# Four edits to a two-group transformer block on one core: the order inside a convolution, where small matmuls stand, and how router coefficients are turned

## The chip, the cores and the metric

The kernel runs on one core of a Trainium2 chip. A core has a matrix engine (TensorE, PE in the profile; PEld is its weight load), a vector engine (VectorE, DVE), a scalar engine (ScalarE, ACT), GpSimd (POOL) and a queue that here issues every transfer (SyncE, SP). Each engine runs its own list of instructions in order; they meet at semaphores. The metric is the time of one execution on the device in microseconds (us); the median of several runs counts.

## What is computed

For 32 samples of 32 channels by 512 positions:

```python
# stage 1: a convolution whose kernels depend on the sample, a masked dense layer, a residual
att   = softmax(gelu(gelu(cond @ W0 + b0) @ W1 + b1) @ W2 + b2)      # (32, 8)
c     = einsum('boi,bih->boh', att-weighted kernels, x) + att @ bias_k
attn  = einsum('ds,td->st', w1, w2) * sparse_mask                    # (512, 512)
x     = x + gelu(einsum('bds,st->bdt', c, attn) + b2)
# stage 2: a grouped convolution (9 taps, 4 groups), a dense layer with routed low-rank parts, a residual
z     = conv1d(x, weight, groups=4, pad=4) + (cond @ c_weight.T)[:, :, None] + bias[None, :, None]
q     = z.mean(axis=1) @ Wq.T
coeffs= softmax(q @ lora_keys.T / sqrt(128))                         # (32, 8)
out   = x + z @ W_org.T + einsum('be,bser,ero->bso', coeffs, z @ lora_down, lora_up)
```

All is float32. Large products are done in three matmuls: each operand is split into a rounded high part and a low rest, and high x high, low x high and high x low are summed.

## The kernel before, in words

The samples are worked in two groups of 16 (g = 0 and 1); the channels and samples of a group are the 512 columns of a matmul, and the 512 positions stand in four chunks of 128 partitions. The order of every engine's work is written out by hand, as one list for each engine, and waits on semaphores tie the lists together.

TensorE's list is: warm-up (L842); the product of w1 and w2 (s, L845 to L897), with the small matmuls of the conditioning between them, among them the context (L865 to L868, one matmul for each group, each of two passes); cond(0), the first convolution of group 0 (L902); y of group 0 (L903 to L923); cond(1) and half of y of group 1 (L924, L925); conv(0), the second convolution of group 0 (L929); the rest of y of group 1 (L930, L931); h, the low-rank products, for group 0 (L932 to L948) with the folded keys (L939 to L942) and the router's scores (L946) between them; base (L950 to L954); conv(1) (L956); delta of group 0 (L960); and then h, router scores, base and delta of group 1 (L963 to L986).

Between y and conv the rows are regrouped through memory. VectorE adds the gelu to x (`residual`, L500), SP stores each of the four chunks (`spill`, L231) and loads it back in another layout (`regroup`, L239 to L242): a main part, and an edge part with the neighbours of each stretch. ScalarE rounds the main part for each of four channel groups (`hi_of_main`, L361), VectorE copies the edge part (`second_edge`, L518) and subtracts (`lo_of_edge`, L522, and `lo_of_main`, L528).

conv(g) (L770 to L789) has five matmuls for each of the four channel groups: two with the rounded main part (L779, L780), one with the copied edges (L784; its weights carry the low edge weights and the context), one with the edges' high and low parts (L786), one with the main rest (L789).

The folded keys are the product of the query weights and the router's keys. Their weights, wq, are loaded (L284) into the upper half of x's buffer, which is free once cond(1) is done; ScalarE copies the product out of PSUM (L443). The router's scores of a group use them with the sums of z.

The router's coefficients are 16 rows of 128 numbers on VectorE (L555). They are needed as 128 rows of 16. `coef_on_rows` (L811) turns them with a matmul in the midst of base, VectorE copies the result (L560), and `scale_h` (L567) multiplies h by it. `lo_of_h` (L572) takes h's rest, for which delta waits.

The context is computed with the embeddings spread in a zeroed tile `emb_rep` (L580, L588), so that the result lands on the partitions of the context's rows; VectorE adds a bias (L597) and splits it (L636, L638), and ScalarE writes it into the edge weights (L412).

SP's list starts with loads in the order of L249 to L269, and goes on with the spills and regroups of group 0, x of group 1 for the residual (L282), wq (L284), the up weights (L287), then group 1 and the stores.

Of the kernel before, what the change touches and what calls it, by code (L numbers as in the profile page):

```python
# [11 lines left out]
P = 128  # L12
# [3 lines left out]
Q = L // P  # L16
# [38 lines left out]
def adaln_attn_ffn(nc, x, x_t, small, const, bias_k, kernels_k, attn_w1, attn_w2t, mask, wq, conv_w, edge_w,  # L55
                   ffn_w, lora_down, lora_up, out):
    with ExitStack() as ctx:
        def sb(name, shape, dt=F32):
            return ctx.enter_context(nc.sbuf_tensor(name, shape, dt))

        def sem(name):
            return ctx.enter_context(nc.semaphore(name))
# [3 lines left out]
        ones = sb("ones", [P, P])  # L66
        ones_r = sb("ones_r", [P, P], F32R)
        table_dummy = sb("table_dummy", [1, 3])
# [30 lines left out]
        emb_rep = sb("emb_rep", [P, NG, P])  # L99
# [22 lines left out]
        coef = sb("coef", [P, E, RC])  # L122
        coef_rows = sb("coef_rows", [P, BG])
# [9 lines left out]
        wq_sb = h32[:, 0, :]  # L133
# [32 lines left out]
        ctx_ps = bank[7][:, 0:NG * C]  # L166
        keys_ps = bank[4][:, 0:Q * E]
        router_ps, coef_ps = bank[7][0:BG, 0:E], bank[7][:, 64:64 + BG]
# [9 lines left out]
        ones_ok, ones_r_ok, zeros_ok, emb_ok = sem("ones_ok"), sem("ones_r_ok"), sem("zeros_ok"), sem("emb_ok")  # L178
# [20 lines left out]
        coef_ok, coef_mm, coef_rows_ok = sem("coef_ok"), sem("coef_mm"), sem("coef_rows_ok")  # L199
# [13 lines left out]
        def _(sp):  # L213
# [45 lines left out]
            load_mask(1)  # L259
            sp.dma_start(conv_raw[:, 0, :], conv_w).then_inc(conv_in, 16)  # L260
# [20 lines left out]

            load_x1(1)  # L282
            sp.wait_ge(cond_mm, 2 * Q)
            sp.dma_start(wq_sb, wq).then_inc(wq_in, 16)  # L284
# [23 lines left out]
        @block.gpsimd  # L308
        def _(pool):
            nc.gpsimd.memset(ones[:, :], 1.0).then_inc(ones_ok, 1)  # L310
            nc.gpsimd.memset(ones_r[:, :].bitcast(F32), 1.0).then_inc(ones_r_ok, 1)

        @block.scalar
        def _(act):
# [90 lines left out]
            hi_of_cond(0, 3)  # L405
            act.wait_ge(conv_in, 32)
# [11 lines left out]
            act.wait_ge(ctx_step, 3)  # L418
# [23 lines left out]
            act.wait_ge(keys_mm, 1)  # L442
            nc.scalar.copy(folded_keys[:, :, :], keys_ps.rearrange("p (q e) -> p q e", q=Q)).then_inc(keys_ok, 1)  # L443
# [13 lines left out]
        def _(dve):  # L457
# [100 lines left out]
            def coef_to_rows(g):  # L558
                dve.wait_ge(coef_mm, g + 1)
                nc.vector.tensor_copy(coef_rows[:, :], coef_ps).then_inc(coef_rows_ok, 1)  # L560
                dve.wait_ge(coef_rows_ok, g + 1)

            def scale_h(g, j):
                dve.wait_ge(h_mm, g * Q + j + 1)
                if g and j == 0:
                    dve.wait_ge(h_hi, Q)
                nc.vector.tensor_tensor(h32[:, j, :].rearrange("p (o b) -> p o b", b=BG), h_ps[j][:, :].rearrange("p (o b) -> p o b", b=BG),  # L567
                                        coef_rows[:, :].unsqueeze(1).broadcast_to([P, C, BG]), ALU.mult).then_inc(h_ok, 1)
# [11 lines left out]
            nc.vector.memset(emb_rep[:, :, :], 0.0).then_inc(zeros_ok, 1)  # L580
# [5 lines left out]
            for v in range(2):  # L586
                at = 2 * ER + v * ER
                nc.vector.tensor_copy(emb_rep[:, :, at:at + BG], part("emb_t").rearrange("p (g b) -> p g b", g=NG)).then_inc(emb_ok, 1)  # L588
# [8 lines left out]
            nc.vector.tensor_tensor(ctx32[:, :, :], ctx_ps.rearrange("p (g o) -> p g o", g=NG),  # L597
                                    part("ctx_bias").unsqueeze(1).broadcast_to([P, NG, C]), ALU.add).then_inc(ctx_step, 1)
# [36 lines left out]
            dve.wait_ge(ctx_step, 1)  # L635
            nc.vector.tensor_copy(ctx_hi[:, :, :], ctx32[:, :, :]).then_inc(ctx_step, 1)  # L636
            dve.wait_ge(ctx_step, 2)
            nc.vector.tensor_tensor(ctx_lo[:, :, :], ctx32[:, :, :], ctx_hi[:, :, :].bitcast(F32), ALU.subtract).then_inc(ctx_step, 1)  # L638
# [72 lines left out]
        def _(pe):  # L711
            def keep_warm(n):
                for _ in range(n):
                    pe.matmul(s_ps[0][:, 0:P], ones[:, :], ones[:, :], start=True, stop=True)  # L714
# [55 lines left out]
            def conv(g):  # L770
                def dst(grp):
                    return z_ps[g][grp][:, :].rearrange("p (m b) -> p m b", b=BG)

                def cols(grp):
                    return slice(grp * P, (grp + 1) * P)

                for grp in range(GROUPS):
                    pe.wait_ge(main_hi_ok, g * GROUPS + grp + 1)
                    pe.matmul(dst(grp), conv_hi[:, 0, cols(grp)], conv_cols(main_hi, grp), start=True, stop=False)  # L779
                    pe.matmul(dst(grp), conv_lo[:, cols(grp)], conv_cols(main_hi, grp), start=False, stop=False)  # L780
                pe.wait_ge(edge2_ok, g + 1)
# [33 lines left out]
            def base(g, c):  # L815
                cols = slice(c * P, (c + 1) * P)
                for q in range(Q):
                    if c == 0 and q == 2:
                        coef_on_rows(g)
                    mm = three(out_ps[c][:, :], ffn_hi[:, q, cols], ffn_lo[:, q, cols], z_hi_sb[:, q, :], z_lo_sb[:, q, :], q == 0, False)  # L820
                mm.then_inc(base_mm, 1)
# [77 lines left out]
            pe.wait_ge(ones_r_ok, 1)  # L899
            pe.wait_ge(zeros_ok, 3)  # L900
            pe.wait_ge(ctx_step, 1)
            cond(0)  # L902
            pe.wait_ge(s_masked, Q)  # L903
# [46 lines left out]
            base(0, 0)  # L950
            base(0, 1)
            base(0, 2)
            pe.wait_ge(coef_rows_ok, 1)
            base(0, 3)  # L954
# [19 lines left out]
            base(1, 0)  # L974
            base(1, 1)
            base(1, 2)
            pe.wait_ge(coef_rows_ok, 2)
# [121 lines left out]
```

## Time and profile before

| what | value |
|---|---|
| time, median of 3 runs | 132.76 us (132.33 to 132.94) |
| the profiled execution, its own time | 132.11 us |
| its span, first to last instruction | 130.3 us |
| TensorE busy | 125.6 us (96%), 624 matmul passes |
| VectorE busy | 89.7 us (69%) |
| ScalarE busy | 51.9 us (40%) |
| granted TensorE clock, mean | 1.000 |
| TensorE's waits that are listed | 1.0 us at L714 (start), 1.0 us at L779 |

Busy is the time in which an engine has an instruction under way. Matmuls are pipelined, so that one is listed as running until it has drained while the next has long begun; the distance from start to start tells what each costs. In a timeline a row has the start, the length, the engine, the line, the operation with output and inputs, the shapes, a count where several rows are merged, and in brackets how long the engine had stood still before it and what ended that. Tiles that share a buffer go by one name there: w_hi in the convolution is the regrouped rows.

### The profile page before, as it was taken

How to read it: one execution, taken by the hardware profiler on the slowest of the kernel's cores; microseconds unless marked ns; L12 is line 12 of the kernel's file. 1: busy time of each engine (PE TensorE's matmuls, PEld its weight loads, DVE VectorE, ACT ScalarE, POOL GpSimd, SP SyncE). 2: the span in 40 equal slices, each digit the busy share in tenths (PEclk: the TensorE clock that was granted, in tenths of full speed). 3: DMA queues.
4: the chain of work that ended last, by engine and by line, in shares of the span. 5: the costliest groups of instructions: out<-in, count | busy, mean ns of one | idle time of the engine just before them, and what ended most of it. 6: DMA issues, size and time to landing. Idle time of an engine off the chain costs nothing.

```text
span 130.3 us, 1653 instructions
## 1 busy us (share of the span) xinstructions
PE 125.6 (96%) x624; PEld 104.6 (80%) x624; DVE 89.7 (69%) x144; ACT 51.9 (40%) x89; POOL 0.5 (0%) x6
## 2 busy tenths in 40 slices
PE   6999999999999699999999999999999999999992
PEld 6887889888998378888788887888887888898891
DVE  4568999979998949999689994799902019302231
ACT  4299119998655663772505930240001007000000
POOL 1000000000000000000000000000000000000000
PEclk9999999999999999999999999999999999999999
DMA  3999999917799970062995000000260000000232
GB/s 131 314 376 337 415 429 393 420 68 162 182 264 226 382 317 0 0 141 61 251 226 126 0 0 0 0 0 0 83 244 0 0 0 0 0 0 5 87 145 90
DMA packets 14424, 19.14 MB, mean 147 GB/s; under 512 B 9137, under 2 KB 9809, under 8 KB 13521
## 3 DMA queue, kind: packets, MB, share of 16 engines
q1 hardware_dynamic: 14416, 19.04, 46.1%
q8 instruction: 5, 0.08, 0.3%
q14 instruction: 3, 0.02, 0.0%
HBM read 14.84 MB, written 4.19 MB: 146 GB/s over the span
## 4 chain that ended last, share of the span: by engine, by line
PE 69%; DVE 17%; DMA 6%; ACT 4%; issue 2%; POOL 0%; DVEq 0%; ACTq 0%; POOLq 0%
PE bank L721 13%; PE bank L722 13%; PE bank L723 13%; PE bank L802 6%; PE bank L803 6%; PE bank L808 6%; DMA x_sb<-spilled 4%; PE bank L714 3%; PE bank L717 2%; DMA spilled<-x 2%; DVE x L500 2%; DVE s_lo L490 2%; DVE cond_lo_sb L494 2%; DVE mix_rows L472 2%; PE bank L779 2%
## 5 line engine op out<-in xcount | busy, mean ns | idle before, releaser
L721 PE MATMUL bank<-z_hi_sb,ffn_hi 128*128 128x512 f32 (+1 forms) x36 | 13.4, 372 | 0.0
L723 PE MATMUL bank<-z_lo_sb,ffn_hi 128*128 128x512 f32 (+1 forms) x36 | 13.2, 367 | 0.0
L722 PE MATMUL bank<-s_hi,cond_lo_sb 128*128 128x512 f32 (+1 forms) x36 | 13.2, 366 | 0.0
L722 PE MATMUL bank<-z_hi_sb,ffn_lo 128*128 128x512 f32 (+1 forms) x36 | 13.2, 366 | 0.0
L721 PE MATMUL bank<-s_hi,cond_hi_sb 128*128 128x512 f32 (+1 forms) x36 | 13.2, 366 | 0.0
L723 PE MATMUL bank<-s_lo,cond_hi_sb 128*128 128x512 f32 (+1 forms) x36 | 13.2, 366 | 0.0
L802 PE MATMUL bank<-z_hi_sb,down_hi 128*128 128x512 f32 x32 | 12.8, 401 | 0.0
L576 DVE TENSOR_TENSOR x<-bank,x 128x512 f32<-128x512 f32 x7 | 4.6, 686 | 11.7 <-PE bank L723 11.5
L803 PE MATMUL bank<-z_hi_sb,down_lo 128*128 128x512 f32 x32 | 12.5, 390 | 0.0
L533 DVE STREAM_TRANSPOSE mask_sb<-bank 128x512 f32<-128x512 f32 x8 | 8.0, 1068 | 4.5 <-PE bank L789 4.5
L367 ACT CAST z_hi_sb<-mask_sb 128x512 fp32r<-128x512 f32 x8 | 5.0, 620 | 12.2 <-DVE mask_sb L533 12.2
L808 PE MATMUL bank<-z_lo_sb,down_hi 128*128 128x512 f32 x32 | 8.4, 390 | 0.0
L723 PEld LDWEIGHTS bank<-z_lo_sb,ffn_hi 128*128 128x128 f32 x36 | 6.8, 189 | 1.1
L721 PEld LDWEIGHTS bank<-s_hi,cond_hi_sb 128*128 128x128 f32 x36 | 6.8, 189 | 1.1
L722 PEld LDWEIGHTS bank<-s_hi,cond_lo_sb 128*128 128x128 f32 x36 | 6.8, 189 | 1.1
L723 PEld LDWEIGHTS bank<-s_lo,cond_hi_sb 128*128 128x128 f32 x36 | 6.8, 189 | 1.1
L722 PEld LDWEIGHTS bank<-z_hi_sb,ffn_lo 128*128 128x128 f32 x36 | 6.8, 189 | 1.1
L721 PEld LDWEIGHTS bank<-z_hi_sb,ffn_hi 128*128 128x128 f32 x36 | 6.8, 189 | 1.1
L738 PEld LDWEIGHTS bank<-mix,x_sb 128*128 128x128 f32 x64 | 7.5, 192 | 0.2
L379 ACT CAST s_hi<-x_sb 128x512 fp32r<-128x512 f32 x8 | 4.6, 617 | 7.4 <-DVE x_sb L567 7.4
L738 PE MATMUL bank<-mix,x_sb 128*128 128x128 f32 x64 | 7.5, 275 | 0.0
L545 DVE TENSOR_REDUCE zsum<-mask_sb 128x64 f32<-128x2048 f32 x2 | 7.2, 3620 | 0.0
(128 smaller groups left out, 250.2 us busy)
## 6 DMA issues: line engine op xcount, KB each, us to landing
x_sb<-in_x SPq DMA_DIRECT2D x8, 256.0 KB, 7.6
x<-in_x_t SPq DMA_DIRECT2D x2, 1024.0 KB, 7.8
spilled<-x SPq DMA_DIRECT2D x8, 256.0 KB, 3.2
x_sb<-spilled SPq DMA_DIRECT2D x8, 256.0 KB, 5.0
out<-x SPq DMA_DIRECT2D x7, 256.0 KB, 2.3
w_raw<-in_attn_w SPq DMA_DIRECT2D x4, 256.0 KB, 4.3
w_raw<-in_attn_w2t SPq DMA_DIRECT2D x4, 256.0 KB, 4.5
mask_sb<-in_mask SPq DMA_DIRECT2D x2, 512.0 KB, 7.0
```

What stands on the lines that cost most here:

```text
L367: nc.scalar.copy(own_cols(z_hi_sb, grp), own_cols(z32, grp)).then_inc(z_hi, 1)
L379: nc.scalar.copy(h_hi_sb[:, j, :], h32[:, j, :]).then_inc(h_hi, 1)
L533: nc.vector.transpose(z32.rearrange("p q (o g b) -> p g b q o", o=PG, g=GROUPS)[:, grp], z_ps[g][grp][:, :].rearrange("p (m b) -> p b m", ...
L545: nc.vector.tensor_reduce(zsum[:, :, :], z32.rearrange("p q (o b) -> p q b o", b=BG), AX.X, ALU.add).then_inc(zsum_ok, 1)
L576: nc.vector.tensor_tensor(x1[:, g, c, :], out_ps[c][:, :], x1[:, g, c, :], ALU.add).then_inc(out_ok, 1)
L721: pe.matmul(dst, lhs_hi, rhs_hi, start=first, stop=False)
L722: pe.matmul(dst, lhs_lo, rhs_hi, start=False, stop=False)
L723: return pe.matmul(dst, lhs_hi, rhs_lo, start=False, stop=last)
L738: mm = pe.matmul(dst, x_sb[:, t, q * P:(q + 1) * P], mix[:, t], start=False, stop=u == TG - 1)
L802: pe.matmul(h_ps[j][:, :], down_hi[:, q, cols], z_hi_sb[:, q, :], start=q == 0, stop=False)
L803: pe.matmul(h_ps[j][:, :], down_lo[:, q, cols], z_hi_sb[:, q, :], start=False, stop=False)
L808: mm = pe.matmul(h_ps[j][:, :], down_hi[:, q, cols], z_lo_sb[:, q, :], start=False, stop=q == Q - 1)
```

## The change

Four edits.

1. In conv(g) the matmul with the copied edges comes first for all four channel groups and opens the accumulation; the main part follows.
2. wq is loaded ahead of the convolution's weights, into a part of x1 that is loaded later; the folded keys are computed on TensorE right behind cond(0), in bank 1 of PSUM in place of bank 4; ScalarE copies them behind its copies of cond of group 0. SP waits for them ahead of loading x of group 1, and TensorE waits for the copy ahead of the third chunk of y.
3. The context of both groups comes from one matmul: group 1's embeddings stand in columns 0 to 63 of `emb_rep`, group 0's in columns 64 to 127. VectorE fills it with four copies in place of two and adds the bias in two instructions of 64 partitions in place of one of 128.
4. The router's coefficients are turned by four 32x32 transposes on VectorE; the matmul and the copy go, and TensorE waits for the coefficients themselves before the last base chunk (for the PSUM bank of the scores). `coef` has 32 rows in place of 128.

One memset of ones on GpSimd also goes: the two tiles of ones become one.

```diff
-        ctx_ps = bank[7][:, 0:NG * C]
-        keys_ps = bank[4][:, 0:Q * E]
-        router_ps, coef_ps = bank[7][0:BG, 0:E], bank[7][:, 64:64 + BG]
+        ctx_ps = bank[7][:, 0:C]
+        keys_ps = bank[1][:, 0:Q * E]
+        router_ps = bank[7][0:BG, 0:E]
-        wq_sb = h32[:, 0, :]
+        wq_sb = x1[:, 1, 0, :]
@@ SP
             load_mask(1)
+            sp.dma_start(wq_sb, wq).then_inc(wq_in, 16)
             sp.dma_start(conv_raw[:, 0, :], conv_w).then_inc(conv_in, 16)
...
+            sp.wait_ge(keys_mm, 1)
             load_x1(1)
-            sp.wait_ge(cond_mm, 2 * Q)
-            sp.dma_start(wq_sb, wq).then_inc(wq_in, 16)
@@ ScalarE
             hi_of_cond(0, 3)
+            act.wait_ge(keys_mm, 1)
+            nc.scalar.copy(folded_keys[:, :, :], keys_ps.rearrange("p (q e) -> p q e", q=Q)).then_inc(keys_ok, 1)
...
             load_table(ACT.Exp, 2)
-            act.wait_ge(keys_mm, 1)
-            nc.scalar.copy(folded_keys[:, :, :], keys_ps.rearrange("p (q e) -> p q e", q=Q)).then_inc(keys_ok, 1)
@@ VectorE
             def coef_to_rows(g):
-                dve.wait_ge(coef_mm, g + 1)
-                nc.vector.tensor_copy(coef_rows[:, :], coef_ps).then_inc(coef_rows_ok, 1)
-                dve.wait_ge(coef_rows_ok, g + 1)
+                dve.wait_ge(coef_ok, g + 1)
+                for v in range(P // B):
+                    nc.vector.transpose(coef_rows[v * B:(v + 1) * B, :],
+                                        coef[:, :, :].rearrange("b e r -> b (e r)")[:, v * B:(v + 1) * B]).then_inc(coef_rows_ok, 1)
+                dve.wait_ge(coef_rows_ok, (g + 1) * (P // B))
...
-            for v in range(2):
-                at = 2 * ER + v * ER
-                nc.vector.tensor_copy(emb_rep[:, :, at:at + BG], part("emb_t").rearrange("p (g b) -> p g b", g=NG)).then_inc(emb_ok, 1)
+            for g in range(NG):
+                for v in range(2):
+                    at = (NG - 1 - g) * 2 * ER + v * ER
+                    nc.vector.tensor_copy(emb_rep[:, at:at + BG], part("emb_t")[:, g * BG:(g + 1) * BG]).then_inc(emb_ok, 1)
...
-            nc.vector.tensor_tensor(ctx32[:, :, :], ctx_ps.rearrange("p (g o) -> p g o", g=NG),
-                                    part("ctx_bias").unsqueeze(1).broadcast_to([P, NG, C]), ALU.add).then_inc(ctx_step, 1)
+            for g in range(NG):
+                first = (NG - 1 - g) * 2 * ER
+                nc.vector.tensor_tensor(ctx32[2 * ER:P, g, :], ctx_ps[first:first + 2 * ER, :], part("ctx_bias", first + 2 * ER, first),
+                                        ALU.add).then_inc(ctx_step, 1)
@@ TensorE, conv(g)
+                pe.wait_ge(edge2_ok, g + 1)
+                for grp in range(GROUPS):
+                    pe.matmul(dst(grp), edge_w2[:, g, grp].rearrange("p s o -> p (s o)"), conv_cols(edge2, grp),
+                              start=True, stop=False)
                 for grp in range(GROUPS):
                     pe.wait_ge(main_hi_ok, g * GROUPS + grp + 1)
-                    pe.matmul(dst(grp), conv_hi[:, 0, cols(grp)], conv_cols(main_hi, grp), start=True, stop=False)
+                    pe.matmul(dst(grp), conv_hi[:, 0, cols(grp)], conv_cols(main_hi, grp), start=False, stop=False)
                     pe.matmul(dst(grp), conv_lo[:, cols(grp)], conv_cols(main_hi, grp), start=False, stop=False)
-                pe.wait_ge(edge2_ok, g + 1)
                 pe.wait_ge(edge_lo_ok, g + 1)
                 for grp in range(GROUPS):
-                    pe.matmul(dst(grp), edge_w2[:, g, grp].rearrange("p s o -> p (s o)"), conv_cols(edge2, grp),
-                              start=False, stop=False)
                     pe.matmul(dst(grp), conv_hi[:, 1, cols(grp)], conv_cols(edge, grp), start=False, stop=False)
@@ TensorE
-            def coef_on_rows(g):
-                pe.wait_ge(coef_ok, g + 1)
-                pe.matmul(coef_ps, coef[:, :, :].rearrange("b e r -> b (e r)"), cpart("eye")[:, 0:BG], start=True, stop=True).then_inc(coef_mm, 1)
...
-                    pe.wait_ge(emb_ok, 2)
-                    for g in range(NG):
-                        mm = pe.matmul(ctx_ps[:, g * C:(g + 1) * C], emb_rep[:, g, :], part("ctx_w_t"), start=True, stop=True)
-                    mm.then_inc(ctx_mm, 1)
+                    pe.wait_ge(emb_ok, 4)
+                    pe.matmul(ctx_ps, emb_rep[:, :], part("ctx_w_t"), start=True, stop=True).then_inc(ctx_mm, 1)
...
             cond(0)
+            pe.wait_ge(s_masked, 2)
+            pe.wait_ge(wq_in, 16)
+            for q in range(Q):
+                mm = pe.matmul(keys_ps[:, q * E:(q + 1) * E], wq_sb[:, q * P:(q + 1) * P], part("keys_t"), start=True, stop=True)
+            mm.then_inc(keys_mm, 1)
             pe.wait_ge(s_masked, Q)
...
             for n, c in enumerate(CHUNKS):
+                if n == 2:
+                    pe.wait_ge(keys_ok, 1)
...
-            pe.wait_ge(wq_in, 16)
-            for q in range(Q):
-                mm = pe.matmul(keys_ps[:, q * E:(q + 1) * E], wq_sb[:, q * P:(q + 1) * P], part("keys_t"), start=True, stop=True)
-            mm.then_inc(keys_mm, 1)
...
-            base(0, 2)
-            pe.wait_ge(coef_rows_ok, 1)
-            base(0, 3)
+            base(2)
+            pe.wait_ge(coef_ok, 1)
+            base(3)
```

## Rows read from the trace of the kernel before

**Rows 1.** The head of the page: busy us (share of the span) xinstructions

```profile
span 130.3 us, 1653 instructions
...
PE 125.6 (96%) x624; PEld 104.6 (80%) x624; DVE 89.7 (69%) x144; ACT 51.9 (40%) x89; POOL 0.5 (0%) x6
```

**Rows 2.** The waits of TensorE: us in total, times, longest us

```profile
...
PE bank L779 <- ACT w_hi L361: 1.0, 1, 1.0
```

**Rows 3.** The timeline of TensorE from cond(0) to y of group 0

```profile
18.49 3.73 PE L738 MATMUL bank<-mix,x_sb 128*128 128x128 f32 x32
21.98 2.10 PE L742 MATMUL bank<-cond_hi_sb,s_hi 128*128 128x512 f32 x8
...
25.75 1.98 PE L742 MATMUL bank<-cond_lo_sb,s_hi 128*128 128x512 f32 x8
```

**Rows 4.** The timeline of TensorE where conv(0) begins

```profile
42.06 1.07 PE L742 MATMUL bank<-cond_lo_sb,s_hi 128*128 128x512 f32 x4
44.11 0.48 PE L779 MATMUL bank<-w_hi,conv_hi 128*128 128x512 f32 x1 [0.98 <-ACT w_hi L361]
44.43 0.41 PE L780 MATMUL bank<-w_hi,conv_lo 128*128 128x512 f32 x1
44.68 0.41 PE L779 MATMUL bank<-w_hi,conv_hi 128*128 128x512 f32 x1
```

**Rows 5.** The timeline of VectorE, the edge copy of group 0

```profile
40.24 1.21 DVE L518 CAST w_lo<-mask_sb 64x2048 fp32r<-64x2048 f32 x1
```

**Rows 6.** The timeline of TensorE around the folded keys

```profile
60.02 0.95 PE L941 MATMUL bank<-small_sb,x_sb 128*128 128x8 f32 x8
60.82 0.49 PE L802 MATMUL bank<-z_hi_sb,down_hi 128*128 128x512 f32 x1
61.15 0.40 PE L803 MATMUL bank<-z_hi_sb,down_lo 128*128 128x512 f32 x1
```

**Rows 7.** The timeline of SP's queue, the issue of the convolution's weights

```profile
9.21 0.68 SPq L260 DMA_DIRECT2D conv_raw<-in_conv_w  x1
```

**Rows 8.** Transfers: issues, KB each, median us from issue to landing

```profile
w_raw<-in_ffn_w SPq DMA_DIRECT2D x1, 1024.0 KB, 11.9
...
conv_raw<-in_conv_w SPq DMA_DIRECT2D x1, 256.0 KB, 7.4
```

**Rows 9.** The timeline of ScalarE before the gelus of group 0

```profile
22.12 1.08 ACT L334 CAST cond_hi_sb<-bank 128x512 fp32r<-128x512 f32 x2
...
26.44 1.13 ACT L412 CAST edge_w<-ctx_hi 32x512 fp32r<-32x512 f32 x2 [0.27 <-DVE ctx_lo L638]
27.60 1.27 ACT L343 ACTIVATE s<-bank,small_sb 128x512 f32<-128x512 f32 x2
```

**Rows 10.** The timeline of TensorE around the context

```profile
8.65 0.63 PE L867 MATMUL bank<-small_sb,emb_rep 128*128 128x32 f32 x4
9.12 0.71 PE L717 MATMUL bank<-w_hi 128*128 128x512 f32 x2
```

**Rows 11.** The timeline of VectorE, the mix of group 0

```profile
17.55 0.69 DVE L474 TENSOR_TENSOR mix<-mix_rows,const_sb 128x512 f32<-128x512 f32 x1
```

**Rows 12.** The timeline of TensorE around the turned coefficients of group 0

```profile
68.29 0.29 PE L813 MATMUL bank<-const_sb,coef 128*128 128x16 f32 x2
68.43 0.48 PE L721 MATMUL bank<-z_hi_sb,ffn_hi 128*128 128x512 f32 x1
68.74 0.40 PE L722 MATMUL bank<-z_hi_sb,ffn_lo 128*128 128x512 f32 x1
```

**Rows 13.** The timeline of VectorE: a transpose, the coefficients' copy, lo_of_h

```profile
50.99 1.07 DVE L533 STREAM_TRANSPOSE mask_sb<-bank 128x512 f32<-128x512 f32 x1
...
68.61 0.17 DVE L560 COPY coef_rows<-bank 128x16 f32<-128x16 f32 x1 [0.83 <-PE bank L813]
...
77.19 2.49 DVE L572 TENSOR_TENSOR s_lo<-x_sb,s_hi 128x512 fp32r<-128x512 f32 x4
```

**Rows 14.** The timeline of TensorE, the first delta of group 0

```profile
82.86 0.40 PE L721 MATMUL bank<-s_hi,cond_hi_sb 128*128 128x512 f32 x1
```

More of the change, by code:

```diff
@@ L65, in adaln_attn_ffn @@
         const_sb = sb("const_sb", [P, CONST_N])
-        ones = sb("ones", [P, P])
         ones_r = sb("ones_r", [P, P], F32R)
+        ones = ones_r[:, :].bitcast(F32)
         table_dummy = sb("table_dummy", [1, 3])
@@ L98, in adaln_attn_ffn @@
         mix_rows = sb("mix_rows", [P, TG, C])
-        emb_rep = sb("emb_rep", [P, NG, P])
+        emb_rep = sb("emb_rep", [P, P])
         ctx32 = sb("ctx32", [P, NG, C])
@@ L121, in adaln_attn_ffn @@
         router_inv = sb("router_inv", [BG, 1])
-        coef = sb("coef", [P, E, RC])
-        coef_rows = sb("coef_rows", [P, BG])
+        coef = sb("coef", [B, E, RC])
+        coef_rows = sb("coef_rows", [P, B])
         down_raw, ffn_raw, up_raw = w1_raw, w2_raw, w1_raw
@@ L177, in adaln_attn_ffn @@
         down_in, ffn_in, up_in = sem("down_in"), sem("ffn_in"), sem("up_in")
-        ones_ok, ones_r_ok, zeros_ok, emb_ok = sem("ones_ok"), sem("ones_r_ok"), sem("zeros_ok"), sem("emb_ok")
+        ones_ok, zeros_ok, emb_ok = sem("ones_ok"), sem("zeros_ok"), sem("emb_ok")
         w1_hi_ok, w1_lo_ok, w2_hi_ok, w2_lo_ok = sem("w1_hi_ok"), sem("w1_lo_ok"), sem("w2_hi_ok"), sem("w2_lo_ok")
@@ L198, in adaln_attn_ffn @@
         zsum_ok, router_mm, router_step, router_exp_ok = sem("zsum_ok"), sem("router_mm"), sem("router_step"), sem("router_exp_ok")
-        coef_ok, coef_mm, coef_rows_ok = sem("coef_ok"), sem("coef_mm"), sem("coef_rows_ok")
+        coef_ok, coef_rows_ok = sem("coef_ok"), sem("coef_rows_ok")
         h_mm, h_ok, h_hi, h_lo = sem("h_mm"), sem("h_ok"), sem("h_hi"), sem("h_lo")
@@ L309, in _ @@
         def _(pool):
-            nc.gpsimd.memset(ones[:, :], 1.0).then_inc(ones_ok, 1)
-            nc.gpsimd.memset(ones_r[:, :].bitcast(F32), 1.0).then_inc(ones_r_ok, 1)
+            nc.gpsimd.memset(ones, 1.0).then_inc(ones_ok, 1)
         @block.scalar
@@ L417, in _ @@
                            cpart("onehot", P, 2 * ER).unsqueeze(1).broadcast_to([P - 2 * ER, M * GROUPS, BG])).then_inc(onehot_ok, 1)
-            act.wait_ge(ctx_step, 3)
+            act.wait_ge(ctx_step, 4)
             context_weights(slice(2 * ER, 3 * ER), ctx_hi)
@@ L567, in scale_h @@
                 nc.vector.tensor_tensor(h32[:, j, :].rearrange("p (o b) -> p o b", b=BG), h_ps[j][:, :].rearrange("p (o b) -> p o b", b=BG),
-                                        coef_rows[:, :].unsqueeze(1).broadcast_to([P, C, BG]), ALU.mult).then_inc(h_ok, 1)
+                                        coef_rows[:, 0:BG].unsqueeze(1).broadcast_to([P, C, BG]), ALU.mult).then_inc(h_ok, 1)
             def lo_of_h(g, j):
@@ L579, in _ @@
             nc.vector.memset(bias_rhs[2 * B:P].bitcast(F32), 0.0).then_inc(zeros_ok, 1)
-            nc.vector.memset(emb_rep[:, :, :], 0.0).then_inc(zeros_ok, 1)
+            nc.vector.memset(emb_rep[:, :], 0.0).then_inc(zeros_ok, 1)
             dve.wait_ge(w2_in[0], 16)
@@ L634, in _ @@
                 lo_of_cond(0, q)
-            dve.wait_ge(ctx_step, 1)
-            nc.vector.tensor_copy(ctx_hi[:, :, :], ctx32[:, :, :]).then_inc(ctx_step, 1)
             dve.wait_ge(ctx_step, 2)
-            nc.vector.tensor_tensor(ctx_lo[:, :, :], ctx32[:, :, :], ctx_hi[:, :, :].bitcast(F32), ALU.subtract).then_inc(ctx_step, 1)
+            nc.vector.tensor_copy(ctx_hi[2 * ER:P], ctx32[2 * ER:P]).then_inc(ctx_step, 1)
+            dve.wait_ge(ctx_step, 3)
+            nc.vector.tensor_tensor(ctx_lo[2 * ER:P], ctx32[2 * ER:P], ctx_hi[2 * ER:P].bitcast(F32), ALU.subtract).then_inc(ctx_step, 1)
             dve.wait_ge(s_lo_ok, Q)
@@ L713, in keep_warm @@
                 for _ in range(n):
-                    pe.matmul(s_ps[0][:, 0:P], ones[:, :], ones[:, :], start=True, stop=True)
+                    pe.matmul(s_ps[0][:, 0:P], ones, ones, start=True, stop=True)
             def s_kind(lhs, rhs, d, q):
@@ L809, in h_lo_terms, with base @@
                 mm.then_inc(h_mm, 1)
-            def coef_on_rows(g):
-                pe.wait_ge(coef_ok, g + 1)
-                pe.matmul(coef_ps, coef[:, :, :].rearrange("b e r -> b (e r)"), cpart("eye")[:, 0:BG], start=True, stop=True).then_inc(coef_mm, 1)
-            def base(g, c):
+            def base(c):
                 cols = slice(c * P, (c + 1) * P)
                 for q in range(Q):
-                    if c == 0 and q == 2:
-                        coef_on_rows(g)
                     mm = three(out_ps[c][:, :], ffn_hi[:, q, cols], ffn_lo[:, q, cols], z_hi_sb[:, q, :], z_lo_sb[:, q, :], q == 0, False)
@@ L897, in _ @@
                 s_kind(w1_hi, w2_lo, 3, q).then_inc(s_mm, 1)
-            pe.wait_ge(ones_r_ok, 1)
             pe.wait_ge(zeros_ok, 3)
-            pe.wait_ge(ctx_step, 1)
+            pe.wait_ge(ctx_step, 2)
             cond(0)
+            pe.wait_ge(s_masked, 2)
[3 more added lines that the diff above has]
+            mm.then_inc(keys_mm, 1)
             pe.wait_ge(s_masked, Q)
@@ L949, in _ @@
             pe.wait_ge(ffn_ok, Q)
-            base(0, 0)
-            base(0, 1)
-            base(0, 2)
-            pe.wait_ge(coef_rows_ok, 1)
-            base(0, 3)
+            base(0)
+            base(1)
+            base(2)
+            pe.wait_ge(coef_ok, 1)
+            base(3)
             pe.wait_ge(h_ok, Q)
@@ L973, in _ @@
                 h_lo_terms(j)
[L974 to L977, printed above, removed]
+            base(0)
+            base(1)
+            base(2)
+            pe.wait_ge(coef_ok, 2)
             pe.wait_ge(h_ok, 2 * Q)
```

## The prediction

> **What bounds the kernel now.** I read the head of the page first: TensorE is busy for 125.6 of 130.3 us of span [rows 1]. A pipelined matmul counts as busy while it drains, so that share alone does not prove a bound; the order of the starts does. The waits of TensorE come second: behind the start-up there is one, 0.98 us at L779, the first matmul of the convolution of group 0, which waits for ScalarE's rounding of the regrouped rows [rows 2]. The timeline of TensorE comes third: everywhere else a 512-column matmul follows the one ahead by about 0.23 us, from eight in 1.98 us [rows 3] and four in 1.07 [rows 4]: (1.98 - 1.07) / 4 = 0.2275. So TensorE's queue is the path, and an instruction taken from it is worth its step in the sequence of starts, not its listed duration. VectorE, ScalarE and the transfers matter only where a wait of TensorE ends on them.
>
> **Convolution opened by its edge pass.** The four matmuls at L742 start at 42.06, so the last starts at 42.06 + 3 x 0.2275 = 42.74 and the next could start at 42.97. L779 starts at 44.11, 1.14 us later. Its successor comes 0.32 us behind it (44.43), where the step after that is 0.25 (44.68): 0.07 more for starting up again. The stall costs 1.21 us [rows 4]. The change puts four edge matmuls there, 4 x 0.25 = 1.0 us; they were run later anyway, so nothing is added. They need VectorE's edge copy, done at 40.24 + 1.21 = 41.45 [rows 5], not the regrouped main rows. The 1.21 us are gained in full if TensorE meets no wait before or behind the four. In group 1 the order costs nothing: no wait is listed there [rows 2].
>
> **Folded keys moved.** Taken out at L941: eight passes from 60.02 to 60.82, 0.80 us, and the matmul behind them needs 0.33 instead of 0.23 to the next (61.15): 0.90 us [rows 6]. Put in after cond(0), where y starts at 21.98 today. The eight cost 0.80 (their steps at 60 us) to 0.95; the nearest rows there, 32 passes of L738 from 18.49 to 21.98, step by 0.109, that is 8 x 0.109 = 0.87. I take 0.85. The start-up behind small matmuls is paid there already: the eight L742 from 21.98 take 2.10 against 1.98 [rows 3]. So the move by itself is worth 0.90 - 0.85 = 0.05 us; its place matters, since it stands ahead of the stall.
>
> Its DMA takes the place of conv_w in SP's queue, issued at 9.21 [rows 7]. That load landed 7.4 us after issue, so wq lands near 16.6; with the slowest landing of the table, 11.9 us, at 21.1 [rows 8]. Both come before keys start (21.9). The 0.25 MB go ahead of the conv weights, down, x1 and x, which land the time of one such load later; none ends a wait of TensorE today [rows 2]. SP's new wait ahead of load_x1(1) stands behind the last regroup of group 0, long after keys. The new wait of ScalarE for keys_mm stands behind its copies of cond, which end at 22.12 + 1.08 = 23.20; keys end near 22.9. The added copy takes some 0.2 us, and the 0.27 us for which ScalarE idles before 26.44 hide it [rows 9]. Without that cover the first gelu of group 0, and the spills behind it, slip by 0.2. The wait for keys_ok at the third chunk finds it done some 5 us before.
>
> **One context matmul.** Four passes become two: 9.12 - 8.65 = 0.47 us becomes 0.23, so 0.23 at most [rows 10]. It can't all arrive: cond(0) waits for the mix, which VectorE ends at 17.55 + 0.69 = 18.24 [rows 11], and L738 starts at 18.49 today [rows 3]. The 0.25 us between hold the signal too, and a start from a stall costs 0.07. Bounds 0 and 0.23; I take 0.10. VectorE's extra small instructions lie before it waits for ScalarE's exponentials.
>
> **Coefficients by transposes.** L813 starts at 68.29, where L721 would have; L722 starts at 68.74 instead of 68.29 + 0.23 = 68.52: 0.22 us, twice, 0.44 [rows 12]. VectorE loses its 0.83 us wait for TensorE and a copy of 0.17, and gains four transposes of 32x32. No such row exists here; the bounds are that copy, 0.17 (128x16), and L533, 1.07 (128x512), each [rows 13]. I take 0.2, near the first, as the block is 32 columns wide. Four are then 0.8, under the 1.0 they replace. At 1.07 they are 4.3 and end 3.3 us later than today. In group 1 only the old copy stands there; TensorE has no wait on it before the last base.
>
> **Sum.** 1.21 + 0.05 + 0.10 + 0.44 = 1.80 us. The profiled execution took 132.11 us with 130.3 of span, so 1.8 lie around it, untouched: 130.3. The median of the runs shown, 132.76, stands 0.65 above the profiled execution; 132.76 - 1.80 = 130.96. I predict **130.9 us**.
>
> **Does the chain behind the opening hold?** TensorE comes to the convolution 0.85 - 0.10 = 0.75 us later, at 43.72, and to the main rows at 44.72. The edge copy on VectorE moves at most with TensorE, to 42.2: no wait. The main rows hang on the gelus of group 0. The first gelu starts at 27.60 [rows 9]; its y is done at 25.75 + 3 x 0.2275 + 0.39 (one matmul, 1.98 - 7 x 0.2275) = 26.82, 27.57 when moved, so it does not slip. The second y moves to 28.5, where that gelu starts near 28.2: 0.3 us of slip, carried on through VectorE, spill and regroup. The main rows are then usable at 44.11 + 0.3 = 44.4, ahead of 44.72.
>
> **Rivals.**
> A. The opening fills nothing, as edge copy or main rows come too late, and the convolution goes on at 44.11 plus a slip of 0 to 0.75. For: the margin is 0.3 us and rests on transfers through memory. Against: the edges have 1.5 us. Then the gap still swallows the added keys, and what is left is 0.90 + 0.44 less the slip: 1.34 to 0.59, about 1.0: 131.7.
> B. The transposes are dear. coef_to_rows(0) is followed on VectorE by scale_h, the edges and main of group 1, and lo_of_h, which ends at 77.19 + 2.49 = 79.68 [rows 13]. The first delta matmul, at 82.86 [rows 14], waits for it and comes about 1.58 us earlier (1.80 less the second 0.22). The point is 1.0 + 1.58 = 2.6 us for four, or 0.65 each. At 1.07, stall 3.3 - 1.58 = 1.7 if VectorE starts no earlier, 0.7 if it gains the 1 us that its router step does: 132.6 to 131.7.
> The Trainium skill (VectorE: DVE Perf Modes, Two Vector instructions with no wait between them) has an instruction held until the earlier Vector instructions are finished when its output begins in another quadrant of 32 partitions than the last one written. The four outputs begin at 0, 32, 64 and 96, so by that rule nothing overlaps, which speaks for B; no row here shows such a chain. The same page of the Trainium skill (The three transpose paths) gives 311 ns for 128x128, so as an estimate four blocks cost at most 1.24 us: short of 2.6.
> C. Slower: wq arrives late. Then TensorE stands at keys, and ScalarE behind keys_mm, with the conv weights, context weights and gelus queued behind it, so the spills slip too. The price is landing less 21.9; it decides from 21.9 + 1.80 = 23.7. A landing at 25.0 gives 130.96 + 3.1 = 134.1. Against: it would have to be 15.8 us from issue, beyond 11.9.
> D. The freed time ends in another wait later, on VectorE, ScalarE or the regroup of group 1, and little is left: 132.5. For: all of them were timed against the later TensorE. Against: the delta wait has 82.86 - 79.68 = 3.2 us and needs 1.6.
>
> **How the numbers follow.** Forecast 0.68 (130.4 to 131.3, from keys at 0.80 to 0.95, context 0 to 0.23, and the spread of runs), A 0.13, B 0.06, C 0.04, D 0.09. The range 130.1 to 132.1 takes in the forecast and A and the better half of B. No change means within 0.5%, 0.66 us, which is about what a measurement of this kernel can tell. Faster: 0.68 + 0.13 + 0.03 of B = 0.84; same: 0.03 of B + 0.07 of D = 0.10; slower: C and 0.02 of D = 0.06.
>
> **What would show it.** No wait of TensorE at the convolution, and edge matmuls starting near 43.7. Eight small passes near 22, none near 59, with h terms back to back there. Base steps of 0.23 with nothing between, twice. Four VectorE transposes of about 0.2 us. A span near 128.5. The prediction is wrong if TensorE's waits list wq, main rows or h_lo, or if the passes at 22 cost over 1 us.

## The result and the profile after

The changed kernel takes 131.52 us (median of 7 runs, 130.96 to 132.14) against 132.72 for the kernel before on the same chip. The ratio is 0.9916 [0.9886, 0.9945]: 0.84% of 132.7 is 1.1 us gained, where the sum of the prediction had 1.80 and its range 130.1 to 132.1. The profiled execution took 130.96 us, 1.15 less than the one before. Some executions of either kernel are disturbed; the ratios leave those out, so a median here and there doesn't quite agree with its ratio.

The head of the page of the changed kernel, busy us with share of the span and instructions, beside [rows 1]:

```profile
span 129.2 us, 1647 instructions
...
PE 125.1 (97%) x618; PEld 104.0 (81%) x618; DVE 91.5 (71%) x153; ACT 52.1 (40%) x89; POOL 0.4 (0%) x5
```

The six passes that left TensorE's list are the two of the context and the four of the turned coefficients. VectorE has nine instructions more. TensorE's waits in the changed kernel, beside [rows 2]:

```profile
PE bank L720 <- POOL ones_r L310: 1.0, 1, 1.0
PE bank L789 <- ACT w_hi L360: 0.5, 1, 0.5
```

About half of the wait is left. It stands at the same place, the first main matmul of the convolution (now L789), and ends on the same thing, ScalarE's rounding of the regrouped rows. The timeline of TensorE there, changed kernel, beside [rows 4]:

```profile
43.77 1.14 PE L785 MATMUL bank<-w_lo,edge_w 128*128 128x512 f32 x4
45.38 0.51 PE L789 MATMUL bank<-w_hi,conv_hi 128*128 128x512 f32 x1 [0.47 <-ACT w_hi L360]
45.73 0.41 PE L790 MATMUL bank<-w_hi,conv_lo 128*128 128x512 f32 x1
45.97 0.43 PE L789 MATMUL bank<-w_hi,conv_hi 128*128 128x512 f32 x1
```

The edge passes fill the gap from 43.77 on, with nothing ahead of them to wait for. After four steps of 0.25 the main part could start at 44.77; it starts at 45.38, 0.61 later, and the step behind it is 0.35 in place of 0.25. The stall costs 0.71 us where it cost 1.21: of the gap, 0.50 is gained.

Why the rows come at 45.4 stands in the chain of waits, one line per step (start, length, what). First the kernel before, then the changed one:

```profile
35.54 2.87 DMA spilled<-x
38.43 4.90 DMA x_sb<-spilled
```

```profile
35.21 0.68 DVE x L499
35.91 2.90 DMA spilled<-x
38.83 5.86 DMA x_sb<-spilled
44.71 0.63 ACT w_hi L360
```

The last spill leaves 0.37 us later, and the last regroup starts 0.40 later, for which the forecast had 0.3. But that regroup, the same 256 KB, then takes 5.86 us in place of 4.90. ScalarE's rounding starts at 44.71; before, it started at

```profile
43.35 2.17 ACT L361 CAST w_hi<-x_sb 128x512 fp32r<-128x512 f32 x4 [1.41 <-DMA x_sb<-spilled]
```

That is 1.36 us later: 0.40 from the chain, 0.96 from the transfer. The other steps, changed kernel: in the timeline of TensorE and its weight loads, beside [rows 3, 6, 12],

```profile
18.31 1.86 PEld L744 LDWEIGHTS bank<-mix,x_sb 128*128 128x128 f32 x16 [0.25 <-DVE mix L473]
...
21.99 0.96 PE L904 MATMUL bank<-small_sb,x 128*128 128x8 f32 x8
22.80 0.48 PE L748 MATMUL bank<-cond_hi_sb,s_hi 128*128 128x512 f32 x1
...
68.13 0.39 PE L729 MATMUL bank<-z_lo_sb,ffn_hi 128*128 128x512 f32 x1
68.36 0.39 PE L727 MATMUL bank<-z_hi_sb,ffn_hi 128*128 128x512 f32 x1
68.58 0.39 PE L728 MATMUL bank<-z_hi_sb,ffn_lo 128*128 128x512 f32 x1
```

and in the timeline of VectorE, beside [rows 11, 13]:

```profile
17.57 0.69 DVE L473 TENSOR_TENSOR mix<-mix_rows,const_sb 128x512 f32<-128x512 f32 x1
...
67.59 0.90 DVE L561 STREAM_TRANSPOSE coef_rows<-coef 32x32 f32<-32x32 f32 x4
```

The keys run from 21.99 and y behind them starts at 22.80, a price of 0.81. The mix ends at 17.57 + 0.69 = 18.26, where it ended at 18.24, and TensorE's weight loads wait for it. The base steps of 0.23 run through where the coefficients' matmul stood. The four transposes are 0.90 us from the first to the end of the last.

### The profile page after: what moved, and what is told of

The parts are those of the page before. It is cut to its first block, busy times and chain, and to the rows that moved or that the text cites. A ratio compares the mean times of both kernels' runs of the same rounds, so it can differ in the third digit from the quotient of the medians.

```text
span 129.2 us, 1647 instructions
## 1 busy us (share of the span) xinstructions
PE 125.1 (97%) x618; PEld 104.0 (81%) x618; DVE 91.5 (71%) x153; ACT 52.1 (40%) x89; POOL 0.4 (0%) x5
## 4 chain that ended last, share of the span: by engine, by line
PE 84%; DMA 7%; DVE 4%; ACT 2%; issue 1%; POOLq 0%; DVEq 0%; ACTq 0%
PE bank L728 13%; PE bank L727 13%; PE bank L729 13%; PE bank L723 9%; PE bank L809 6%; PE bank L810 6%; PE bank L815 6%; DMA x_sb<-spilled 5%; PE bank L748 4%; PE bank L720 3%; PE bank L744 3%; DMA spilled<-x 2%; PE bank L789 2%; DVE x L499 2%; PE bank L793 2%; PE bank L790 2%
## 5 line engine op out<-in xcount | busy, mean ns | idle before, releaser
L370 ACT ACTIVATE router_exp<-bank,router_bias 16x8 f32<-16x8 f32 x2 | 0.5, 258 | 17.2 <-DVE router_bias L550 17.2
```

## The experiments

The question: where did 0.7 of the 1.80 us go, and why did a transfer of the same size take a microsecond more? First each edit alone, then the transfers around the last regroup, then one suspect by itself.

**Edge passes first, alone** (on the kernel before):

```diff
+                pe.wait_ge(edge2_ok, g + 1)
+                for grp in range(GROUPS):
+                    pe.matmul(dst(grp), edge_w2..., conv_cols(edge2, grp), start=True, stop=False)
                 for grp in range(GROUPS):
                     pe.wait_ge(main_hi_ok, g * GROUPS + grp + 1)
```

> The kernel before with the first edit alone. Both theories have TensorE come to the convolution of group 0 near 43.0 us and do the edge matmuls in the gap (1.0 us). Theory 'keys delay the rows' (the main rows of group 0 land later in the changed kernel because the folded keys stand ahead of y): here the main rows are rounded first at 43.4 us as before, TensorE's wait at them is below 0.2 us, gain 1.0 to 1.2 us. Rival 'transfers wander' (the regroup's last transfer takes 4.9 to 5.9 us by itself, whatever stands ahead): the first rounding comes anywhere from 43.3 to 44.4 us, and gain and spread follow it: 0.2 to 1.2 us.

Measured: 0.9924 [0.9895, 0.9953], 1.0 us: by itself this edit gains about as much as the whole change. Its trace is of its slowest execution (132.6 us, median 131.33), which is no faster than the kernel before: the last regroup takes 6.2 us there, the rounding starts at 44.79, later than either expectation had it, and TensorE still waits 1.1 us at the first main matmul.

**Keys moved, alone:**

```diff
+            sp.dma_start(wq_sb, wq).then_inc(wq_in, 16)
             sp.dma_start(conv_raw[:, 0, :], conv_w).then_inc(conv_in, 16)
...
+            sp.wait_ge(keys_mm, 1)
             load_x1(1)
```

> The kernel before with the second edit alone (folded keys behind cond(0), their weights loaded early). No edge matmuls fill the gap, so the convolution starts when the main rows are rounded. 'Keys delay the rows': the gelus and residuals of group 0 slip by 0.37 us as in the changed kernel and the last regroup takes 1 us longer, so the first rounding comes near 44.7; the 0.90 us won near 60 us pays for a convolution 1.36 us later: 0.4 us slower. Rival 'transfers wander': slip 0.37 alone on the average, 0.5 us faster.

Measured: 1.0065 [1.0039, 1.0091], 0.86 us slower, where 0.4 was expected if the keys delay the rows. TensorE's wait in this kernel:

```profile
PE bank L779 <- ACT w_hi L361: 2.0, 1, 2.0
```

and its chain of waits:

```profile
36.18 2.98 DMA spilled<-x
39.18 6.23 DMA x_sb<-spilled
```

TensorE should have used the gap for the keys. The wait instead grew to 2.0 us, since the regroup was issued 0.75 later and took 1.3 longer. An edit that trades 0.90 us at one place for 0.81 at another can't cost 0.86 by its own work; the regroup does it.

**Context alone**, the single matmul in place of two:

```diff
-                    for g in range(NG):
-                        mm = pe.matmul(ctx_ps[:, g * C:(g + 1) * C], emb_rep[:, g, :], part("ctx_w_t"), ...)
+                    pe.matmul(ctx_ps, emb_rep[:, :], part("ctx_w_t"), ...)
```

> The kernel before with the third edit alone (one context matmul). Theory 'the mix is the gate': TensorE comes 0.2 us earlier to cond(0), waits for the mix there, and the end does not move: 0.0 us. Rival, the term of the sum: 0.1 us faster, up to 0.23.

Measured: 1.0009 [0.9985, 1.0033]. Nothing was gained, as the mix on VectorE sets the start of cond(0): in this trace TensorE's weight loads for it wait 0.3 us for the mix.

**Transposes alone** (the two tiles of ones merged as well, for room):

```diff
-                nc.vector.tensor_copy(coef_rows[:, :], coef_ps).then_inc(coef_rows_ok, 1)
+                for v in range(P // B):
+                    nc.vector.transpose(coef_rows[v * B:(v + 1) * B, :], coef...[:, v * B:(v + 1) * B])...
```

> The kernel before with the fourth edit alone (with the two tiles of ones made one, for room). Two turning matmuls of 0.22 us go from a stretch where TensorE does not wait: 0.44 us faster. Rival: VectorE's transposes or an earlier base move a wait behind them, and the gain is below 0.2 us.

Measured: 0.996 [0.9933, 0.9987], 0.5 us (0.2 to 0.9) for a forecast of 0.44. The four parts sum to 1.0 - 0.86 - 0.1 + 0.5 = 0.5, the change gave 1.1: the parts meet in the same gap and don't add.

**x of group 1 held back** until the regroups have landed, on the changed kernel, on the kernel before, and on the keys' move alone:

```diff
+            sp.wait_ge(main_in, 64)
             load_x1(1)
```

> The changed kernel with x of group 1 (1 MB) loaded only when the main rows of group 0 have landed. Theory 'x competes': the last regroup takes 4.9 to 6.2 us from issue because the 1 MB issued right behind it shares the transfer engines; alone it takes 4.5 us or less, the main rows are rounded near 43.4 us, TensorE's wait at them goes, and the time falls by 0.7 us or more against the changed kernel (130.7 or less where the kernel before takes 132.5). Rival 'transfers wander': the last regroup still takes 5 to 6 us, the time stays near 131.4. If x then lands after 55 us, its residual is late and this shows as a wait of VectorE for the transfer.

> The kernel before with the same delay of x of group 1 (its wq behind it). 'x competes': its wait at the convolution (1.0 us in the profile, more in the median run) shrinks by the same 0.7 us or more: 131.8 or less. 'Transfers wander': no change, 132.5.

> The kernel before with the keys moved (second edit alone) and with x of group 1 delayed. Moving the keys alone cost 0.86 us where 0.90 less a slip of 0.4 us was to be won. Theory 'slip and competition': the keys bring the last regroup and x so together that they compete more (1.3 us on the average); with x delayed, moving the keys is 0.5 us faster than the kernel before with x delayed. Rival 'the keys' place itself': something else between y and the convolution is later by 1.3 us, and with x delayed the keys' move still costs 0.8 us.

Measured: 0.9871 [0.9837, 0.9904] on the changed kernel, 0.9993 [0.9965, 1.0021] on the kernel before, 0.9975 [0.9952, 0.9999] on the keys' move. With x held back the changed kernel has no wait left at the convolution and gains 1.7 us, next to the 1.80 of the sum. The last regroup took 5.2, 4.5 and 5.1 us. So the 1 MB of x that is issued 0.3 us behind it is a competitor, but not the whole difference: with x out of the way the landings still differ by 0.6 to 0.7 us. Two expectations were missed: the kernel before gained nothing where 0.7 us was expected (its landing is only 0.4 us shorter), and the keys' move is 0.24 us ahead of it by the ratios, where 0.5 was expected. Traces run up to about a microsecond apart from the start on (the edge passes of the changed kernel with x held back begin at 44.47, not 43.77), so it is the lengths of landings that are compared.

**The second regroup issued ahead of the fourth spill**, on the changed kernel, on the kernel before, and on the changed kernel with its edge passes put back behind the main ones:

```diff
             spill(0, 2)
-            spill(0, 3)
             regroup(0, 1)
+            spill(0, 3)
             regroup(0, 2)
```

> The changed kernel with one exchange in the queue of transfers: the second regroup of group 0 (chunk 3 with its edges, 0.5 MB) is issued ahead of the last spill, for whose residual it waits today. Theory 'the queue is backed up' (the last regroup lands late because the 0.5 MB ahead of it start only at 36.3 us): they start near 34 us, the last regroup takes 4 us or less from issue, TensorE's wait at the main rows falls by 0.5 us or more and so does the time. Rival 'x competes': the 1 MB behind the last regroup sets its landing; the gain is below 0.3 us.

> The kernel before with one line of SP's list moved: the second regroup is issued ahead of the fourth spill. Theory (the landing of the last regroup sets the gap at the first convolution, and the order on SP sets the landing): the last regroup is issued earlier and lands in under 4.5 us, main rows are rounded near 43.3 to 43.8, most of the 1.21 us gap goes, ratio 0.991 to 0.995 (0.7 to 1.2 us off) with no edge pass moved. Rival (the order only helps where the opening has made TensorE wait for the landing, and before is bounded by residual(0,3) and the copy of the main rows): wait at L779 stays at 0.7 to 1.0, ratio 0.998 to 1.001.

> The changed kernel with the second regroup issued ahead of the fourth spill and the edge passes put back behind the main ones: keys, context and transposes stay. If the edge passes fill a gap of about 1 us that the early regroup cannot close (keys moved ahead bring TensorE to the convolution 0.8 later, so the gap left is at most 1.2 - 0.6): ratio 0.989 to 0.993, 0.3 to 0.9 us above the same kernel with the edge passes first (0.9867). Rival (the early regroup alone closes the gap, the edge passes first add nothing to it): 0.9855 to 0.988, no wait at the first main pass.

Measured: 0.9867 [0.9831, 0.9902], 0.9994 [0.9965, 1.0023] and 0.9901 [0.9873, 0.9929]. In the first no wait is left and the main rows are rounded from 44.33. On the kernel before the order gave nothing, and the first expectation fell: the last regroup lands in 3.0 us there, but is issued some 2 us later, at 40.55, so the rounding starts at 43.59 (43.35 before) and TensorE still waits 0.8 us. The third has a wait of 0.3 us and stands 0.34% or 0.45 us above the first, within the two intervals: that the edge passes are still worth something where the regroup is early is suggested, not shown.

**TensorE's instruction transfer.** What else falls into that landing? The views of transfers of the traces, one microsecond at a time, list an "instruction" queue, q8, which moves 16 KB once in some 19 to 27 us (kernel before and changed kernel). On the page of the changed kernel (queue, transfers, MB, share of 16 engines in the span):

```profile
q8 instruction: 5, 0.08, 0.3%
```

One of the five, in the transfers of the changed kernel from 41 to 42 us:

```profile
q8 instruction: 1, 0.02, 8.0%
```

In the kernel before the same transfer comes in the stretch from 47 to 48 us, behind the landing:

```profile
q8 instruction: 1, 0.02, 6.9%
```

8.0% of 16 engines for 1 us is 1.28 us of one engine, in the middle of a transfer that TensorE waits for. To move it and nothing else, the warming matmuls at the start were made wider and fewer, with the same columns: 12 passes fewer on TensorE's list.

```diff
-                    pe.matmul(s_ps[0][:, 0:P], ones, ones, start=True, stop=True)
+                    pe.matmul(s_ps[0][:, :].rearrange("p (a b) -> p a b", b=P), ones,
+                              ones.unsqueeze(1).broadcast_to([P, N // P, P]), start=True, stop=True)
...
-            keep_warm(8)
+            keep_warm(2)
```

On the changed kernel:

> The changed kernel with the 8 warming matmuls of 128 columns at the start replaced by 2 of 512 columns: the same columns, 12 passes fewer on TensorE's list (a load and a multiply each), so its second 16 KB instruction transfer should come some 12 passes x 0.25 = 3 us later than at 41.0, at 44 or behind the wait for main rows. Theory I (that transfer, inside the landing of the last regroup, costs it about 1 us): the landing takes 4.8 to 5.2 from issue in place of 5.9, the wait at the first main pass shrinks from 0.5 to under 0.2, ratio 0.986 to 0.989. Rival (the landing is late by the shared transfer engines: spill, x and regroup, and the instruction transfer is only beside it): transfer moved, landing still 5.7 or more, wait 0.5 or more, ratio 0.990 to 0.993.

On the keys' move alone:

> The kernel before with the keys' move alone (1.0065) and the same 2 wide warming matmuls in place of 8 narrow ones. Theory I: the second instruction transfer moves from 40.8 to 44 or later, the last regroup lands in about 5 us in place of 6.2, the wait of 2.0 at the first main pass falls to about 1, ratio 0.998 to 1.001. Rival (shared engines, not the instruction transfer): landing 5.8 or more, wait 1.6 or more, ratio 1.004 to 1.008.

Measured: 0.9844 [0.9799, 0.989] and 0.9965 [0.9936, 0.9994], where the same kernels with narrow matmuls had 0.9916 and 1.0065. The first is the fastest kernel of this study: 130.68 us (130.12 to 131.09), 2.1 us under the kernel before. The head of its page:

```profile
PE 124.6 (97%) x606; PEld 102.0 (79%) x606; DVE 91.5 (71%) x153; ACT 52.1 (41%) x89; POOL 0.4 (0%) x5
```

Its waits of TensorE, both at the start:

```profile
PE bank L720 <- POOL ones_r L310: 1.0, 1, 1.0
PE bank L723 <- DVE w_hi L584: 0.2, 1, 0.2
```

Its transfers from 46 to 47 us have the instruction transfer:

```profile
q8 instruction: 1, 0.02, 6.4%
```

and those around 39 us the landing of the last regroup (KB, us from issue):

```profile
x<-in_x_t SPq DMA_DIRECT2D x1, 1024.0 KB, 6.6
x_sb<-spilled SPq DMA_DIRECT2D x1, 256.0 KB, 4.6
```

The timelines of SP's queue, of ScalarE and of TensorE, in this order:

```profile
35.93 0.38 SPq L231 DMA_DIRECT2D spilled<-x  x1
...
36.97 2.29 SPq L242 DMA_DIRECT2D x_sb<-spilled  x3
```

```profile
43.59 2.18 ACT L360 CAST w_hi<-x_sb 128x512 fp32r<-128x512 f32 x4 [1.52 <-DMA x_sb<-spilled]
```

```profile
43.78 1.14 PE L785 MATMUL bank<-w_lo,edge_w 128*128 128x512 f32 x4
44.75 0.41 PE L789 MATMUL bank<-w_hi,conv_hi 128*128 128x512 f32 x1
```

Up to the regroup this is the changed kernel's trace: the last spill is issued at 35.93 (35.91), the edge passes start at 43.78 (43.77). So nothing was won at the start. The transfer has moved from 41 to 46, the regroup lands in 4.6 us in place of 5.9, the rounding starts 1.12 us earlier, and the main part follows the edge passes with no wait. In the keys' kernel the transfer moved from 40 to 44, and the wait of TensorE became

```profile
PE bank L779 <- ACT w_hi L361: 0.5, 1, 0.5
```

and the chain

```profile
36.21 2.96 DMA spilled<-x
39.19 4.76 DMA x_sb<-spilled
```

Issued at the same time as before (39.19, 39.18), the regroup takes 4.76 in place of 6.23 us, and a kernel that was 0.9 us slower than before is 0.5 faster. In both pairs the rival falls, by which the landing would have stayed above 5.7; both gained somewhat more than expected. Ten of the kernels side by side:

| kernel | instruction transfer in | last regroup, us from issue | TensorE's wait at the main rows | ratio |
|---|---|---|---|---|
| before | 47 to 48 | 4.9 | 1.0 | 1 |
| context alone | 49 to 50 | 5.0 | 1.2 | 1.0009 |
| wide warming, changed | 46 to 47 | 4.6 | none | 0.9844 |
| wide warming, keys | 44 to 45 | 4.8 | 0.5 | 0.9965 |
| changed | 41 to 42 | 5.9 | 0.5 | 0.9916 |
| edge passes alone | 41 to 42 | 6.2 | 1.1 | 0.9924 |
| keys alone | 40 to 41 | 6.2 | 2.0 | 1.0065 |
| before, x held back | 49 to 50 | 4.5 | 0.7 | 0.9993 |
| keys, x held back | 40 to 41 | 5.1 | 0.7 | 0.9975 |
| changed, x held back | 41 to 42 | 5.2 | none | 0.9871 |

With x competing the landing is 4.6 to 5.0 where the instruction transfer is outside it and 5.9 to 6.2 where it is inside (and 5.7 with the transposes alone, whose trace has a granted clock of 0.985 and the instruction transfer between 40 and 41); with x held back 4.5, and 5.1 to 5.2. The three kernels with the second regroup early stand apart, as their last regroup starts at another time behind less traffic (3.0 us with the instruction transfer outside, 3.3 and 3.4 inside).

How a transfer on one engine holds up the whole regroup can be read where x is held back, as nothing follows the regroup there. Each of these regroups ends with sixteen small packets, as many as there are transfer engines. In the kernel before with x held back, from 42.2 to 43.4 us, all sixteen come within 0.5 us:

```profile
DMA packets 16, 0.00 MB, mean 0 GB/s; under 512 B 16, under 2 KB 16, under 8 KB 16
```

In the changed kernel with x held back, from 42.8 to 43.2 and from 43.2 to 44.8:

```profile
DMA packets 15, 0.00 MB, mean 0 GB/s; under 512 B 15, under 2 KB 15, under 8 KB 15
```

```profile
DMA packets 3, 0.02 MB, mean 10 GB/s; under 512 B 1, under 2 KB 1, under 8 KB 1
```

Fifteen are through by 43.2. The instruction transfer runs from 41.92 to 43.24; as it ends, a packet of 8 KB starts, another at 44.03 right behind that one, and the sixteenth small packet comes at 44.33, 1.1 us after the fifteenth. So one part of the regroup stood behind the instruction transfer, and the regroup landed with that part. In the keys' move with x held back the last small packet comes at 43.89, 0.7 us after the one before it. That these packets and the instruction transfer share an engine is read from their times; the views name no engine.

What follows, and how far: that the place of this transfer decides about a microsecond of that landing is shown by the two pairs in which little else was changed, in traces and in the ratios, and by the straggling packets. That it is TensorE's follows from the same pairs, as only TensorE's list was shortened. Its place goes with the kernel: the three traces of kernels with TensorE's list as before have it at 47.9 to 49.5 us, the three with the changed list at 41.1 to 41.9, the two with the keys moved at 40.4 to 41.0. What stays open is why it moved in the first place. The keys' eight passes come to 0.81 us ahead of it, and it moved by 7; with the edge passes alone and the transposes alone no pass was added ahead of 41 us, and it came at 41 too. Its place in the executions that were not traced is not known.

## Why the prediction was right, and where not

**Which engine bounds the kernel: right.** Of the 1.15 us between the profiled executions, 1.03 are found in the starts of TensorE's list (the sum below), and no wait listed for TensorE's matmuls behind the start-up ends on VectorE with its nine further instructions.

**The opening: the mechanism right, the size off.** TensorE reaches the convolution at 43.77 (forecast 43.72), and the edge passes start there without a wait. The step that failed is the one under "Does the chain behind the opening hold?": the main rows were to be usable at 44.4, ahead of TensorE at 44.72, with a margin of 0.3. Its slip of 0.3 was near (0.40). But it carried the landing of the last regroup over unchanged, 4.90 us from one trace, and that is a number with a spread of more than the margin: 5.86 here, 4.6 to 6.2 over the kernels with x right behind it. So the term of 1.21 measured 0.50. By its own test (a wait of TensorE that lists the main rows) this step was wrong. With the landing put right, by the wide warming matmuls, by x held back or by the early regroup, the kernels gain 2.1, 1.7 and 1.8 us: the sum of 1.80 was near the price without a stall, which the measured terms put at 1.21 + 0.09 + 0 + 0.44 = 1.74. That the time still lay in the range of 130.1 to 132.1 is owed to the room left for rival A, not to this step.

**Keys moved: right in price.** 0.90 out; 0.81 in, for a forecast of 0.85. wq, rival C, ended no wait. Called "0.05 us by itself", the move alone cost 0.86, through the landing; with the instruction transfer out of it, it gained 0.5. The text had said that its place mattered, and looked to the slip of the rows (0.3), but not to their landing.

**Context: too high.** 0.10 forecast, 0 measured. The low bound was right, and its reason stood in the text: the mix ends when it ended. The weight loads of cond(0) now stand still for 0.25 us until the mix is there. Its first matmul is listed 0.17 earlier, at 18.32, but it ends at 21.99 (21.98 before).

**Coefficients: right.** Base steps of 0.23 with nothing between, four transposes of 0.90 together (forecast 0.8), 0.44 forecast for 0.5 measured alone. Rival B falls: a transpose would have had to cost 0.65. The rule of the Trainium skill on outputs in another quadrant (VectorE: DVE Perf Modes, Two Vector instructions with no wait between them) was cited for it. The transposes step by about 0.23 us at a listed length of 0.20, so they don't overlap, as by that rule, but at this price it doesn't matter. The 311 ns that the prediction took from the Trainium skill (VectorE: DVE Perf Modes, The three transpose paths) stand there for bf16, and the blocks here are float32; measured, four take 0.90 us, within the estimate of 1.24.

**The rivals.** A comes nearest in time (1.0 us, 131.7): main rows late. But it had the opening fill nothing, and it filled its full 1.0 us; what is left is the 0.71 behind it. A slip of 0 to 0.75 was allowed there, and the start of the main part moved by 45.38 - 44.11 = 1.27. D falls: TensorE's list of waits has no new one elsewhere.

**The sum as measured:** 0.50 + (0.90 - 0.81) + 0 + 0.44 = 1.03 us, against 1.15 between the profiled executions and 1.1 by the ratio. (The 0.44 is twice the 0.22 of the matmul that is gone.)

## What to carry to other kernels

Where a gap is closed to within a few tenths, its other end is a transfer's landing, and the length of that from one trace is a sample: look at what shares its time (the next big load, a spill, an instruction transfer), and put a microsecond of spread on it before counting on a margin of 0.3. Price an edit by the stall it stands in front of, not alone: the keys' move went from 0.9 us lost to 0.5 gained with nothing changed but 12 warming passes at the start. Passes that do nothing useful still take room on an engine's list; the same columns in fewer, wider matmuls moved its instruction transfer out of the way, at no cost.

## What was not expected of the hardware

TensorE's list is fetched by a queue of its own, 16 KB at a time, five times in this kernel for its 618 passes, each fetch taking 0.9 to 1.3 us of one transfer engine. Where it falls into the landing of a 256 KB regroup beside a 1 MB load, that takes 5.7 to 6.2 us in place of 4.6 to 5.0, and with x held back the part of the regroup behind it is seen to come last. The Trainium skill (Runtime: NRT & Kernel Launch, Instruction fetch mechanics) describes refills in 16 KiB blocks by the sequencer's own queue and calls their cost mostly hidden. The size agrees with the rows. No wait of TensorE for instructions is listed here, so none of its own cost is seen; it shows up in the transfer next to it, and moving it changed the kernel by 0.7% (0.9916 to 0.9844) and the keys' move by 1.0% (1.0065 to 0.9965).
